# A graph network kernel: the closing convolution in plain fp32 matmuls instead of split fp32r ones

**Trace summary.** The page is one execution under the profiler, slowest core; times in us unless marked ns, Lnnn a source line. Parts: engine busy times, 40 slices in busy tenths (PEclk is TensorE's granted clock), DMA queues, the critical chain, the costliest instruction groups (busy, mean ns, idle before and its releaser), DMA issues.

```text
span 83.7 us, 1838 instructions; the slowest of 8 cores (83.5 to 84.5 us)
## 1 busy us (share of the span) xinstructions
PE 75.3 (90%) x590; PEld 71.7 (86%) x590; DVE 67.8 (81%) x206; ACT 58.7 (70%) x165; POOL 57.5 (69%) x88
## 2 busy tenths in 40 slices
PE   5839879999999999999999999999999995798950
PEld 5729649788999999999999999999999994796940
DVE  0324798989997889888998899978989879999780
ACT  6007434999978888899888988975886769277600
POOL 3034539499848896786997796699664896989300
PEclk9999999999999999999999999999999999999998
DMA  1979998100000000000000000000000000000033
GB/s 30 167 204 310 298 312 305 70 0 8 0 4 0 0 12 0 0 0 0 4 0 0 8 0 0 0 0 0 0 8 0 4 0 0 0 0 4 0 135 116
DMA packets 2889, 4.18 MB, mean 50 GB/s; under 512 B 320, under 2 KB 1600, under 8 KB 2880
## 3 DMA queue, kind: packets, MB, share of 16 engines
q1 hardware_dynamic: 2880, 4.07, 16.6%
HBM read 3.55 MB, written 0.52 MB: 49 GB/s over the span
## 4 chain that ended last, share of the span: by engine, by line
PE 75%; DVE 11%; DMA 6%; SPq 2%; issue 2%; DVEq 0%
DMA adjs<-adj 6%; PE ps_p L243 6%; PE ps_p L250 6%; PE ps_r L198 6%; PE ps_r L195 6%; PE ps_r L194 5%; PE ps_z L194 5%; PE ps_z L195 5%; PE ps_z L198 5%; PE ps_t L230 5%; PE ps_hn L194 3%; PE ps_hn L198 3%; PE ps_hn L195 3%; PE ps_in L198 3%; PE ps_in L194 3%; PE ps_in L195 3%
## 5 line engine op out<-in xcount | busy, mean ns | idle before, releaser
L902 POOL TENSOR_TENSOR h_lo<-h,h_hi 128x256 fp32r<-128x256 f32 x16 | 11.8, 740 | 9.4 <-ACT h_hi L477 9.2
L912 POOL TENSOR_TENSOR zh<-z_g,h 128x256 f32<-128x256 f32 x20 | 15.2, 761 | 1.1 <-ACT z_g L467 1.0
L461 ACT ACTIVATE r_g<-ps_r,b_rz 128x256 f32<-128x256 f32 x20 | 9.5, 476 | 3.5 <-PE ps_r L198 3.2
L664 DVE TENSOR_TENSOR h<-zh,ps_in 128x256 f32<-128x256 f32 x20 | 8.4, 421 | 2.4 <-POOL zh L912 1.8
L473 ACT ACTIVATE ps_in<-ps_in,wr 128x256 f32<-128x256 f32 x20 | 9.0, 451 | 1.9 <-DVE ps_in L651 1.4
L455 ACT ACTIVATE p_hi<-ps_p 128x256 fp32r<-128x256 f32 x20 | 7.7, 386 | 3.7 <-PE ps_p L250 3.7
L643 DVE SCALAR_TENSOR_TENSOR rhn<-ps_hn,wr,r_g 128x256 f32<-128x256 f32 x20 | 9.5, 476 | 0.0
L467 ACT ACTIVATE z_g<-ps_z,b_rz 128x256 f32<-128x256 f32 x20 | 9.5, 473 | 0.0
L657 DVE SCALAR_TENSOR_TENSOR ps_in<-z_g,ps_in 128x256 f32<-128x256 f32 x20 | 8.4, 422 | 1.2 <-ACT ps_in L473 1.2
L637 DVE TENSOR_TENSOR p_lo<-ps_p,p_hi 128x256 fp32r<-128x256 f32 x20 | 8.3, 417 | 0.8 <-ACT p_hi L455 0.7
L651 DVE TENSOR_TENSOR ps_in<-ps_in,rhn 128x256 f32<-128x256 f32 x20 | 8.5, 427 | 0.2
(11 more groups left out here) (150 smaller groups left out, 283.2 us busy)
## 6 DMA issues: line engine op xcount, KB each, us to landing
adjs<-adj SPq DMA_DIRECT2D x4, 256.0 KB, 6.4
adjts<-adj_t SPq DMA_DIRECT2D x4, 256.0 KB, 7.6
xs<-x SPq DMA_DIRECT2D x4, 128.0 KB, 4.7
out<-y SPq DMA_DIRECT2D x4, 128.0 KB, 1.8
wf<-w_first SPq DMA_DIRECT2D x1, 256.0 KB, 4.3
wm<-w_rest SPq DMA_DIRECT2D x1, 256.0 KB, 5.3
wt<-w_tail SPq DMA_DIRECT2D x1, 196.0 KB, 7.2
wr<-w_recur SPq DMA_DIRECT2D x1, 195.0 KB, 4.7
```

What stands on the lines that cost most here:

```text
L461: nc.scalar.activation(r_g[s % 2][:], ps_r[:, 0:N], ACT.Sigmoid, bias=b_rz[:, 0:1]).then_inc(r_done, 1)
L902: nc.gpsimd.tensor_tensor(h_lo[graph[s]][:], h[graph[s]][:], h_hi[graph[s]][:].bitcast(F32), ALU.subtract).then_inc(h_lo_done, 1)
L912: nc.gpsimd.tensor_tensor(zh[s % 2][:], z_g[s % 2][:], h[graph[s]][:], ALU.mult).then_inc(zh_done, 1)
```

**Old kernel.**

- median of 3 runs: 87.08 us (86.8 to 87.17)
- profiled execution: 86.62 us, spans of the cores 83.5 to 84.5 us
- core shown: core 4, span 84.5 us, mean granted clock 0.990
- busy share of the span, page's core: PE 90%, PEld 86%, DVE 81%, ACT 70%, POOL 69%
- chain of waits, page's core: PE 75%, DVE 11%, DMA 6%

**Task.**

```python
def _L1_gnn_ref(x, adj, weight, bias):
    d_inv_sqrt = (jnp.sum(adj, axis=-1) + 1e-05) ** (-0.5)
    adj_norm = d_inv_sqrt[..., :, None] * adj * d_inv_sqrt[..., None, :]
    support = jnp.einsum('bni,io->bno', x, weight)
    return jnp.einsum('bnm,bmo->bno', adj_norm, support) + bias

h = jnp.maximum(_layernorm(x, axis=-1), 0.0)
x = x + _L0_gnn_ref(h, adj, nodemask, ...)      # five GRU layers
h = jnp.maximum(_layernorm(x, axis=-1), 0.0)
x = x + _L1_gnn_ref(h, adj, L1_gnn_weight, L1_gnn_bias)
```

**Modification.** The closing convolution uses plain fp32 matmuls: h2, g, adj_t and the weight are no longer split. Three matmuls become one. ScalarE still copies g out of PSUM, now unrounded, and writes h2 unrounded, which for the first two graphs saves a rounding pass. The rests of h2 and g (VectorE, one of them GpSimd), the rounding of adj_t and of the weight (VectorE) and their rests (GpSimd) go. The warm-up matmuls stay.

```diff
-                pe.wait_ge(h2_hi_done[c], 1)
-                pe.wait_ge(at_hi_done, c + 1)
-                pe.wait_ge(at_lo_done, K * (c + 1))
+                pe.wait_ge(h2_done[c], 1)
+                pe.wait_ge(in_adj_t[c], 16)
                 for i in range(K):
-                    part = slice(i * N, (i + 1) * N)
-                    nc.tensor.matmul(ps_g[c][:, 0:N], tile(h2_hi[c], i), at_hi[c][:, part], start=(i == 0), stop=False)
-                    nc.tensor.matmul(ps_g[c][:, 0:N], tile(h2_hi[c], i), at_lo[c][:, part], start=False, stop=False)
-
-            def conv_g_rest(c):
-
-                pe.wait_ge(h2_lo_done[c], 1)
-                for i in range(K):
-                    last = nc.tensor.matmul(ps_g[c][:, 0:N], tile(h2_lo[c], i), at_hi[c][:, i * N:(i + 1) * N],
-                                            start=False, stop=(i == K - 1))
+                    last = nc.tensor.matmul(ps_g[c][:, 0:N], tile(h2[c], i), adjts[c][:, i * N:(i + 1) * N],
+                                            start=(i == 0), stop=(i == K - 1))
                 last.then_inc(g_ready[c], 1)
...
-                pe.wait_ge(c_hi_done, 1)
-                pe.wait_ge(c_lo_done, 1)
-                pe.wait_ge(g_hi_done[c], 1)
+                pe.wait_ge(in_tail, 16)
+                pe.wait_ge(g_done[c], 1)
...
                 for t in range(K):
-                    nc.tensor.matmul(tile(ps_y[c], t), tile(g_hi[c], t), c_hi[:], start=(t == 0), stop=False)
-                    nc.tensor.matmul(tile(ps_y[c], t), tile(g_hi[c], t), c_lo[:], start=False, stop=False)
-
-            def conv_y_rest(c):
-
-                pe.wait_ge(g_lo_done[c], 1)
-                for t in range(K):
-                    last = nc.tensor.matmul(tile(ps_y[c], t), tile(g_lo[c], t), c_hi[:], start=False, stop=(t == K - 1))
+                    last = nc.tensor.matmul(tile(ps_y[c], t), tile(g[c], t), w_conv, start=(t == 0), stop=(t == K - 1))
                 last.then_inc(y_ready[c], 1)
...
             conv_g(0)
             last_h(3)
             warm_up(2, ps_z)
-            conv_g_rest(0)
             warm_up(3, ps_z)
             conv_g(1)
             conv_y(0)
-            conv_g_rest(1)
-            conv_y_rest(0)
             conv_g(2)
-            conv_g_rest(2)
             conv_g(3)
-            conv_g_rest(3)
             conv_y(1)
-            conv_y_rest(1)
             conv_y(2)
-            conv_y_rest(2)
             conv_y(3)
-            conv_y_rest(3)
...
-            def round_h2(c):
-                act.wait_ge(h2_done[c], 1)
-                nc.scalar.activation(h2_hi[c][:], t2[c][:], ACT.Copy).then_inc(h2_hi_done[c], 1)
-
             def scale_h2(c):
-
                 act.wait_ge(inv2d_done[c], 1)
                 act.wait_ge(t2_done[c], 1)
                 for t in range(K):
-                    last = nc.scalar.activation(tile(h2_hi[c], t), tile(t2[c], t), ACT.Copy,
-                                                scale=inv2d[c][:, t:t + 1])
-                last.then_inc(h2_hi_done[c], 1)
+                    last = nc.scalar.activation(tile(h2[c], t), tile(t2[c], t), ACT.Copy, scale=inv2d[c][:, t:t + 1])
+                last.then_inc(h2_done[c], 1)
...
-            round_h2(0)
             relu_h2(1)
-            round_h2(1)
             conv_g(0)
             scale_h2(2)
             scale_h2(3)
...
-            round_at_steps = (7, 9, 10, 12)
             for s in range(FIRST, STEPS - 1):
-                if s == 6:
-                    dve.wait_ge(in_tail, 16)
-                    nc.vector.tensor_copy(c_hi[:], w_conv).then_inc(c_hi_done, 1)
-                if s in round_at_steps:
-                    round_at(round_at_steps.index(s))
...
             center2(3)
-            rest_h2(1)
-            conv_g(0)
-            scaled_rest_h2(2)
-            scaled_rest_h2(3)
-            conv_g(1)
-            conv_g(2)
-            conv_g(3)
             result(1)
...
-                if s in rest_at_steps:
-                    rest_at(rest_at_steps.index(s) // K, rest_at_steps.index(s) % K)
-                if s == 9:
-                    pool.wait_ge(c_hi_done, 1)
-                    rest(c_lo[:], w_conv, c_hi[:], c_lo_done)
...
-            pool.wait_ge(h2_hi_done[0], 1)
-            rest(h2_lo[0][:], t2[0][:], h2_hi[0][:], h2_lo_done[0])
```

More of the change, by code:

```diff
@@ L82, in build @@
         v_hi, v_lo = sb("v_hi", [P, W3], F32R), sb("v_lo", [P, W3], F32R)
-        c_hi, c_lo = sb("c_hi", [P, P], F32R), sb("c_lo", [P, P], F32R)
         xs = per(B, "xs", [P, N])
@@ L89, in build @@
         edge = per(B, "edge", [P, K * N], F32R)
-        at_hi, at_lo = per(B, "at_hi", [P, K * N], F32R), per(B, "at_lo", [P, K * N], F32R)
         h0 = per(B, "h0", [P, N])
@@ L102, in build @@
         t2 = per(B, "t2_", [P, N])
-        h2_hi, h2_lo = per(B, "h2_hi", [P, N], F32R), per(B, "h2_lo", [P, N], F32R)
-        g_hi, g_lo = per(B, "g_hi", [P, N], F32R), per(B, "g_lo", [P, N], F32R)
+        h2, g = per(B, "h2_", [P, N]), per(B, "g", [P, N])
         y = per(B, "y", [P, N])
@@ L134, in build @@
         summed = sem("summed")
-        h2_done, h2_hi_done, g_hi_done = (by_graph(n) for n in ("h2_done", "h2_hi_done", "g_hi_done"))
+        h2_done, g_done = (by_graph(n) for n in ("h2_done", "g_done"))
         y_scaled = sem("y_scaled")
@@ L142, in build @@
             sem(n) for n in ("t_lo", "p_lo_done", "rhn_done", "cand_done", "zn_done", "h_done"))
[L143 to L148, removed]
+        x2_done, st2_done, mv2_done, ve2_done, shift2_done, t2_done = (
+            by_graph(n) for n in ("x2_done", "st2_done", "mv2_done", "ve2_done", "shift2_done", "t2_done"))
+        ident0, ident_done, const_done, v_hi_done, v_lo_done = (
+            sem(n) for n in ("ident0", "ident_done", "const_done", "v_hi_done", "v_lo_done"))
         ve1_done, inv1_done, ved_done, d2_done = (sem(n) for n in ("ve1_done", "inv1_done", "ved_done", "d2_done"))
         inv2d_done, x3_done = by_graph("inv2d_done"), by_graph("x3_done")
-        u_hi_done, u_lo_done, at_hi_done, at_lo_done, h_first, zh_done, h_lo_done = (
-            sem(n) for n in ("u_hi_done", "u_lo_done", "at_hi_done", "at_lo_done", "h_first", "zh_done",
+        u_hi_done, u_lo_done, h_first, zh_done, h_lo_done = (
+            sem(n) for n in ("u_hi_done", "u_lo_done", "h_first", "zh_done",
                              "h_lo_done"))
@@ L489, in relu_h2 @@
                 for t in range(K):
-                    last = nc.scalar.activation(tile(t2[c], t), tile(x2[c], t), ACT.Relu,
+                    last = nc.scalar.activation(tile(h2[c], t), tile(x2[c], t), ACT.Relu,
                                                 bias=shift2[c][:, t:t + 1], scale=inv2d[c][:, t:t + 1])
                 last.then_inc(h2_done[c], 1)
-            def round_h2(c):
-                act.wait_ge(h2_done[c], 1)
-                nc.scalar.activation(h2_hi[c][:], t2[c][:], ACT.Copy).then_inc(h2_hi_done[c], 1)
             def scale_h2(c):
@@ L502, in scale_h2 @@
                 for t in range(K):
-                    last = nc.scalar.activation(tile(h2_hi[c], t), tile(t2[c], t), ACT.Copy,
-                                                scale=inv2d[c][:, t:t + 1])
-                last.then_inc(h2_hi_done[c], 1)
+                    last = nc.scalar.activation(tile(h2[c], t), tile(t2[c], t), ACT.Copy, scale=inv2d[c][:, t:t + 1])
+                last.then_inc(h2_done[c], 1)
             def conv_g(c):
                 act.wait_ge(g_ready[c], 1)
-                nc.scalar.activation(g_hi[c][:], ps_g[c][:, 0:N], ACT.Copy).then_inc(g_hi_done[c], 1)
+                nc.scalar.activation(g[c][:], ps_g[c][:, 0:N], ACT.Copy).then_inc(g_done[c], 1)
             def conv_y(c):
@@ L665, in new_h @@
                                         ALU.subtract).then_inc(h_done, 1)
-            def round_at(c):
-                dve.wait_ge(in_adj_t[c], 16)
-                nc.vector.tensor_copy(at_hi[c][:], adjts[c][:]).then_inc(at_hi_done, 1)
             def conv_x2(c):
@@ L713, in shift2_of @@
                                                ALU.mult).then_inc(shift2_done[c], 1)
[L715 to L733, removed]
             def result(c):
@@ L879, in rest_u @@
                 rest(u_lo[l][:], u_raw[l][:], u_hi[l][:], u_lo_done)
[L881 to L886, removed]
             def root_d():
@@ L946, in _ @@
             rest_h(0)
-            rest_at_steps = (10, 11, 12, 13, 15, 16, 18, 19)
             for s in range(FIRST, STEPS):
```

**Estimate beforehand.** The tail was taken to bound the kernel: h2 ready at 77.7, one aggregation and three products to 80.0, VectorE's results to about 81.0 instead of 81.49. Gain 0.5 to 0.6, so 86.5 us, range 86.0 to 87.05.

**After the run.** Change in run time: -0.49%.

With the change the kernel takes 86.58 us as the median of 20 runs (86.05 to 87.6), against 86.97 us for the kernel before, timed beside it. The ratio is 0.9951 with a 95% interval of 0.9928 to 0.9974: faster by 0.43 us, between 0.23 and 0.63 us. The ratio counts fast runs alone and leaves out the slow ones (two of the changed kernel), so it is a little lower than that of the two medians.

What follows compares the result with a forecast made beforehand.

Steps and rivals of the forecast that it cites:

- the recurrent steps give nothing: Steps, 20 to 69 us: TensorE is busy for all 49 us, so work taken from VectorE and GpSimd counts nothing.
- VectorE's rests of h2 were the wait to remove: Tail: before, it waits for VectorE's rests of h2, ending at 77.64 us; after, the rests are gone.
- The last graph's h2, which the forecast took for the limit: Tail after the change: the last graph waits for GpSimd's root, then ScalarE; h2 is ready at 77.7 us.
- Four passes (records in the trace) of 128 columns instead of six: Tail, each weight product: four passes of about 0.12 us instead of six, 0.48 us instead of 0.67.
- VectorE's results would then set the end: End of the tail: VectorE's three results of 0.6 us end at about 81.0 us instead of 81.49.
- the second graph's late product: Tail: ScalarE copies the second graph's sums only after the last h2, so its product ends near 79.05 us.
- the longer first aggregation holds back the last graph: Tail: the last graph's transposes come 0.4 us later, of which about 0.2 reaches GpSimd's root.
- The feared slow pace of the fp32 passes: Tail: 0.88 us per 384 columns adds 0.3 to two aggregations, 0.17 per product: 87.6 us; slower had chance 0.07.

**Why the forecast was right, and where it was wrong.**

The kernel became faster by 0.43 us (0.23 to 0.63) of 86.97, where 86.5 us and a gain of 0.5 to 0.6 us were forecast. That the time fits so well is in part luck: the tail gave 0.68 us, more than forecast, and 0.25 us of it did not show in the time. The main cause is the weight product g·weight: as plain fp32 it takes two matmuls instead of six, and VectorE no longer makes a rest of g. To see it, take the closing stage of a core: from VectorE's first instruction on the second graph's x2 (what the closing part starts from) to the end of its last result, 12.51 us before and 11.83 us after on nearly all cores. With the weight product alone in plain fp32, and the rests of h2 still in place, the closing stage took 12.03 us instead of 12.51 and the kernel 85.91 us instead of 86.61. With the aggregation h2·adj_t alone in plain fp32, the stage took 12.31 us and the kernel 86.78 us. The two parts, 0.48 and 0.20 us, make up the whole change's 0.68 us.

**That the recurrent steps give nothing was right.** TensorE is busy for all 49 us between 20 and 69 us, before and after. When VectorE and GpSimd were made to do the dropped rounding again, with nothing reading it, the closing stage stayed at 11.82 us, as short as with the change.

**That VectorE's rests of h2 were the wait to remove was the weak step.** The forecast counted the last graph's work from the moment at which h2 is ready, and let the rests' end of 77.64 us pass for the limit. With the weight product alone in plain fp32 that wait stayed where it was (TensorE goes on 8.68 us after the stage's start, against 8.69) and the kernel gained all the same. The wait was real, but it hid work: while TensorE waited for a rest, it had already done four of the six passes of the third graph's aggregation. In plain fp32 TensorE starts 0.96 us earlier in the stage (7.73 us after its start instead of 8.69), but then has the third graph's whole aggregation before it and the fourth's, 1.10 and 0.86 us in the chain. The aggregations end 9.69 us after the stage's start instead of 9.90. Of 0.96 us, 0.21 are left. The last graph's h2, which the forecast took for the limit, is complete 8.35 us after the stage's start; TensorE comes to it only at 8.67.

Nor was the wait VectorE's alone. Of its four instructions that make the last two graphs' rests, three take 0.34 to 0.35 us and the second takes 0.88, and the 77.64 us are that one's end. It begins with GpSimd's addition on x2 and outlasts it:

```profile
L725 DVE SCALAR_TENSOR_TENSOR h_lo<-t,inv2d,h_hi x4: 339/344/876, 76.5 to 77.8; 128x128 fp32r<-128x128 f32 x4
76.74 0.74 POOL L922 TENSOR_TENSOR x<-x,wt 128x256 f32<-128x256 f32 x1
```

The same holds on all eight cores, and again with the weight product alone in plain fp32 (0.86 to 0.87 us). At 0.35 us it would end near 77.1 us, before TensorE is through with the four passes at 77.4; so moving that addition might have saved up to 0.28 us of TensorE's wait (77.40 to 77.68), an estimate from these rows. No run moved it, and that the addition is the cause is not shown.

**Four passes (records in the trace) of 128 columns instead of six were right**: 0.48 us were forecast for one product, and the chain shows 0.46, against 0.61 before for the first one (78.89 to 79.50 us). A narrow matmul gains from plain fp32, and a wide one loses: an aggregation, with 256 columns to a matmul, takes 0.86 us in four records (0.215 each) against six single passes of 0.118, and a weight product takes 0.115 for a record of 128 columns in fp32 and 0.11 in fp32r. So halving the columns halves a plain fp32 record and leaves an fp32r one nearly as it was. The Trainium skill, in "FP8 and Floating Point Precision", section TensorE Precision Notes, counts four passes through the array for true fp32; the trace agrees if each of a matmul's two records holds two of them (0.215 us for 256 columns). The Trainium skill's "TensorE: Matmul & The Clock Gate", section LDWEIGHTS (loading the stationary operand), gives a formula by which a load of 128 columns is estimated at 107 ns; the trace agrees in so far as the records of a weight product, of either kind, follow each other no faster than 0.11 us on average.

**That VectorE's results would then set the end was right, their size was not.** After the aggregations the stage needed 2.60 us before and 2.14 us after. By the times, three terms of about 0.16 us make that up. The first product is shorter by 0.15. VectorE begins the first result 0.02 us after that product instead of 0.18, since the rest of the last graph's sums (0.42 us from 79.34 us) stood ahead of it in VectorE's order. And the three results end 1.65 us after the first began instead of 1.81, since they no longer wait for TensorE in between. These are not three causes, each worth its 0.16 us. Before, the last result waited for TensorE's last product (until 80.86 us), so an earlier first result would have ended nothing sooner; only when the products are short do VectorE's results set the end, and then a rest ahead of them would hold it. Plain fp32 brings the short products and the missing rest together, and no run parts them. The forecast took 1.8 us for the results as the sum of three busy times of 0.6; back to back they overlap, an instruction of 0.34 us beginning every 0.26 us. (From 79.05 us that sum ends at 80.85, where the forecast says about 81.0.) It also laid the second graph's late product to ScalarE's copy of its sums; the copy was over at 77.9 us, and TensorE came to the product at 79.0, after the last aggregation.

**That the longer first aggregation holds back the last graph was right.** It was forecast to delay GpSimd's root (of the layer norm, needed for h2) by 0.2 us, and the third graph's root began 0.17 us later in the stage (6.13 us after its start instead of 5.96), the fourth's likewise (6.81 instead of 6.64). For the fourth graph this was more than given back, because its root got shorter, as told below; that h2 was not waited for. The third graph's h2, for which TensorE waits in the changed kernel, came 0.17 us later.

**The feared slow pace of the fp32 passes didn't come.** One plain fp32 pair of 384 columns had shown 0.88 us. Three of the four aggregations ran at 0.86 to 0.87 us, and the third took 0.94 until the fourth began (77.04 to 77.98 us), with the granted clock at 1.00, the 2.4 GHz level.

**What stays open is why the time gained less than the tail.** On the chip where the partial changes were timed, the mean span of the cores was 83.86 us before, 83.72 with the aggregation alone, 83.50 with the weight product alone and 83.20 with the whole change and the rounding kept; these follow the stage (0.14, 0.36 and 0.66 us less, for 0.20, 0.48 and 0.68). But the time is set by the slowest core and also holds what lies outside its span. Each run's time less its longest span was on average 2.00 us before (standard error 0.06), 2.13 (0.10) with the aggregation alone, 1.79 (0.01) with the weight product alone and 2.37 (0.11) with the whole change and the rounding kept. So about 0.4 us of the last one's gain in the span went where no instruction of the trace is. With the aggregation alone 0.13 us of the 0.24 us by which the mean time was longer lie there, and the longest span was 0.11 us longer although the mean span was shorter. In the timing of the changed kernel itself that remainder was 2.11 us (0.09), with no figure for the kernel before beside it. So the time doesn't rank the kernels as the stage does: with the weight product alone it gained 0.60 us by the ratio (0.33 to 0.87), with the whole change and the rounding kept 0.36 (0.05 to 0.66). No run tells why.

**What to carry to other kernels.**

Before a split matmul is judged against a plain fp32 one, look at its columns: in this trace three fp32r passes of 256 columns beat a plain fp32 matmul, 0.35 to 0.43 us, and three of 128 lose to it, 0.33 to 0.23 us, before the rounding and the rests are counted. Removing a wait that the chain shows is worth only what it moves the end of that engine's work: work that was done ahead of the wait comes back behind it. And ask of each rest or copy that goes what stood behind it in its engine's order, and whether that was what the end waited for: here the first result no longer queues behind another graph's rest, which counts only because the products got shorter too. Look, too, at the longest of a group of equal instructions and not only at their sum: one of four rests took 0.88 us where the others took 0.35, and it ended the wait.

**What the runs showed of the hardware.**

GpSimd's root (a power on 128x2 elements) is stretched while VectorE works beside it. Its instructions, with the shortest, median and longest duration in ns, are shown for the kernel before, the one with the weight product alone in fp32, the one with the aggregation alone, and the whole change with the rounding kept:

```profile
L917 POOL TENSOR_TENSOR inv2d<-ve,minus_half x4: 707/740/1139, 66.8 to 75.6; 128x2 f32<-128x2 f32 x4
```

```profile
L891 POOL TENSOR_TENSOR inv2d<-ve,minus_half x4: 704/742/1142, 66.7 to 75.5; 128x2 f32<-128x2 f32 x4
```

```profile
L862 POOL TENSOR_TENSOR inv2d<-ve,minus_half x4: 705/739/806, 67.2 to 75.8; 128x2 f32<-128x2 f32 x4
```

```profile
L855 POOL TENSOR_TENSOR inv2d<-ve,minus_half x4: 704/738/801, 67.1 to 76.1; 128x2 f32<-128x2 f32 x4
```

The last root takes 1.14 us where VectorE subtracts h2's rounded part from h2 during it (both in SBUF; 0.41 us from 75.80 us in the kernel before), and 0.80 us in the two kernels without that rest. This agrees with the Trainium skill's "SBUF — State Buffer", section "SBUF: two separate sides", by which a VectorE operation with two SBUF inputs takes a port pair that GpSimd needs. By the same section of the Trainium skill whichever of the two starts first keeps the pair; here the root's record begins first (75.63 us), and it is the root that gets longer, which the trace doesn't explain. The two kernels lack the other rests of h2 as well, of which one begins during the root (76.48 us); no run removed one by itself. The root also varies without any of them: on core 6 of the changed kernel the third graph's took 0.95 us and the fourth's 0.69. In the whole change the shorter root let the last graph's h2 be complete 0.17 us earlier than before, in spite of its later start.
